# The order of the tasks in a two-layer convolution kernel, made anew

### Which function is being tuned?

```python
# layer 0, on gn(x)
pooled = reduce_window(x, 3x3) / 9
idx = (abs(pooled).sum(channels) * 100).astype(int32) % 1000
spatial_out = einsum(se_table[idx], se_proj_w) + se_proj_b      # a table row for every pixel
xf_lo = rfft2(x)[:, :, :16, :9]
mhf_out = irfft2(einsum(xf_lo, mhf_w)) + mhf_bias
spectral_out = irfft2(xf_lo * fw * sp_table[idx2])              # idx2 from the mean magnitude
a, b, c = softmax(gate(mean(mhf_out)))
y = a * spatial_out + b * mhf_out + c * spectral_out + skip(x)
yn = layernorm over the image(y)
x1 = x + y + mlp_w2 @ gelu(mlp_w1 @ yn)
# layer 1
out = x1 + x1 + conv3x3(sign(batchnorm(gn(x1))), sign(weight) * alpha)
```

### What does the change do?

The string `WHOLE_STEP` is replaced. It holds the same tasks. Nothing else in the kernel differs: each task issues the same instructions and waits as before, in another place of its engine's order. The start of the table, the part around `load` 0 to 3, and its end:

```diff
 WHOLE_STEP = """
-stats.8 stats.9 stats.10 gather.0 stats.11 up.0 stats.12 stats.13 y.0 stats.14 spread.0 up.1 down.0 up.2
-stats.15 gather.1 down.1 hot.0 gn_parts.0 up.3 y.1 down.2 down.3 up.4 gn_sums.0 spread.1 waves.0 gn.0 down.4
-up.5 waves_end.0 y_out.0 y_out.1 norm.0 down.5 up.6 pair.1 y.2 gather.3 hot.1 up.7 norm.1 gather.4 gather.6
+gather.0 spread.0 stats.8 stats.9 stats.10 stats.11 stats.12 gather.1 y.0 y.1 stats.13 stats.14 up.0 stats.15
+up.1 down.0 up.2 gn_parts.0 gather.3 down.1 down.2 waves.0 up.3 hot.0 gn_sums.0 waves_end.0 down.3 y_out.0
+y_out.1 up.4 pair.1 gn.0 down.4 gather.4 spread.1 up.5 hot.1 y.2 up.6 down.5 y.3 norm.0 norm.1 norm.2 down.6
...
-dft1.1 y_out.2 turn.3 box.0 gather.9 norm.6 y_out.3 norm.7 dft1.2 turn.4 load.0 turn.5 dft1.3 box.1 pair.2
...
+turn.5 norm.9 norm.10 dft1.4 turn.6 box.2 y.4 hash.0 turn.7 spread.2 dft1.5 norm.11 gather.7 dft1.6 waves.2
+hash.1 load.0 box.3 waves_end.2 norm.12 y_out.4 hash.2 box.4 turn.8 dft1.7 hash.3 box.5 box.6 hash.4 y_out.5
...
+box.7 hash.5 waves_end.3 box.8 hash.6 y_out.6 hot.4 turn.12 norm.15 dft1.11 box.9 spread.3 load.1 hash.7
...
-box.15 hot.5 up.8 hash.14 hash.15 load.1 y_end.8 gather.15 t2.0 later_stats.3 up.9 index.0 waves.4 down.8
-hot.6 waves_end.4 y_out.8 up.10 down.9 index_turn.0 y_out.9 dft2.0 pair.5 up.11 magnitude.0 y.11 mix.0 hot.7
...
+later_stats.3 gather.10 hash.10 box.12 hash.11 y.9 box.13 hot.5 dft1.13 late_lines.0 dft1.14 dft1.15 y_end.8
+hash.12 hash.13 box.14 up.8 waves.4 box.15 waves_end.4 y_out.8 hot.6 hash.14 up.9 hash.15 t2.0 index.0 down.8
+y_out.9 up.10 later_stats.4 pair.5 index_turn.0 down.9 y.11 hot.7 gather.12 later_stats.5 dft2.0 later_stats.6
...
-gate_hidden.0 down.13 waves_end.6 y_out.12 y_out.13 up.14 gate_weights.0 pair.7 hot.9 y.14 up.15 y.15 coef.0
-down.14 y_end.14 coef_turn.0 waves.7 down.15 waves_end.7 y_out.14 load.3 y_out.15 inverse.0 x1_sum.0
-later_stats.6 skip.0 ln.0 later_stats.7 reload.0 lines.0
+up.13 gate_hidden.0 waves.6 down.12 waves_end.6 y_out.12 y_out.13 gate_weights.0 hot.9 up.14 pair.7 y.14
+down.13 coef.0 up.15 y_end.14 down.14 y.15 coef_turn.0 waves.7 waves_end.7 load.3 down.15 y_out.14 y_out.15
+inverse.0 skip.0 x1_sum.0 ln.0 reload.0 lines.0
```

More of the change, by code:

```diff
@@ L66 @@
 WHOLE_STEP = """
-stats.8 stats.9 stats.10 gather.0 stats.11 up.0 stats.12 stats.13 y.0 stats.14 spread.0 up.1 down.0 up.2
-stats.15 gather.1 down.1 hot.0 gn_parts.0 up.3 y.1 down.2 down.3 up.4 gn_sums.0 spread.1 waves.0 gn.0 down.4
-up.5 waves_end.0 y_out.0 y_out.1 norm.0 down.5 up.6 pair.1 y.2 gather.3 hot.1 up.7 norm.1 gather.4 gather.6
-y.3 down.6 norm.2 down.7 norm.3 y_end.2 norm.4 norm.5 turn.0 turn.1 waves.1 dft1.0 turn.2 gather.7 waves_end.1
-dft1.1 y_out.2 turn.3 box.0 gather.9 norm.6 y_out.3 norm.7 dft1.2 turn.4 load.0 turn.5 dft1.3 box.1 pair.2
@@ L72 @@
[L72 to L76, removed]
@@ L77 @@
-y_out.6 box.13 y_out.7 dft1.12 hash.12 pair.4 dft1.13 later_stats.2 dft1.14 y.8 dft1.15 hash.13 y.9 box.14
-box.15 hot.5 up.8 hash.14 hash.15 load.1 y_end.8 gather.15 t2.0 later_stats.3 up.9 index.0 waves.4 down.8
-hot.6 waves_end.4 y_out.8 up.10 down.9 index_turn.0 y_out.9 dft2.0 pair.5 up.11 magnitude.0 y.11 mix.0 hot.7
-spread.4 down.10 y.10 magnitude_sum.0 y_end.11 up.12 waves.5 later_stats.4 down.11 waves_end.5 hot.8 mix.1
-y_out.10 later_stats.5 down.12 y_out.11 mix.2 pair.6 y.12 mod.0 y.13 load.2 up.13 gate_mean.0 waves.6
@@ new lines @@
+norm.3 up.7 gather.6 y_end.2 waves.1 down.7 hot.2 waves_end.1 y_out.2 y_out.3 turn.0 turn.1 norm.4 pair.2
+dft1.0 turn.2 turn.3 dft1.1 y.5 norm.5 dft1.2 box.0 dft1.3 norm.6 turn.4 norm.7 box.1 norm.8 hot.3 y_end.5
+turn.5 norm.9 norm.10 dft1.4 turn.6 box.2 y.4 hash.0 turn.7 spread.2 dft1.5 norm.11 gather.7 dft1.6 waves.2
+hash.1 load.0 box.3 waves_end.2 norm.12 y_out.4 hash.2 box.4 turn.8 dft1.7 hash.3 box.5 box.6 hash.4 y_out.5
+turn.9 pair.3 y.6 dft1.8 turn.10 y.7 turn.11 dft1.9 norm.13 later_stats.0 waves.3 norm.14 gather.9 dft1.10
@@ new lines @@
+box.7 hash.5 waves_end.3 box.8 hash.6 y_out.6 hot.4 turn.12 norm.15 dft1.11 box.9 spread.3 load.1 hash.7
+y_out.7 turn.13 later_stats.1 turn.14 dft1.12 box.10 hash.8 hash.9 later_stats.2 pair.4 turn.15 box.11 y.8
+later_stats.3 gather.10 hash.10 box.12 hash.11 y.9 box.13 hot.5 dft1.13 late_lines.0 dft1.14 dft1.15 y_end.8
+hash.12 hash.13 box.14 up.8 waves.4 box.15 waves_end.4 y_out.8 hot.6 hash.14 up.9 hash.15 t2.0 index.0 down.8
+y_out.9 up.10 later_stats.4 pair.5 index_turn.0 down.9 y.11 hot.7 gather.12 later_stats.5 dft2.0 later_stats.6
@@ L85 @@
+gather.13 y.10 magnitude.0 up.11 spread.4 y_end.11 mix.0 hot.8 waves.5 magnitude_sum.0 down.10 waves_end.5
+mix.1 y_out.10 y_out.11 pair.6 mix.2 gather.15 up.12 load.2 mod.0 y.12 gate_mean.0 y.13 later_stats.7 down.11
+up.13 gate_hidden.0 waves.6 down.12 waves_end.6 y_out.12 y_out.13 gate_weights.0 hot.9 up.14 pair.7 y.14
+down.13 coef.0 up.15 y_end.14 down.14 y.15 coef_turn.0 waves.7 waves_end.7 load.3 down.15 y_out.14 y_out.15
+inverse.0 skip.0 x1_sum.0 ln.0 reload.0 lines.0
 """
```

### What did one profiled run look like?

One profiled execution on the slowest core, in us unless ns is written; L12 is line 12 of the kernel. 1 busy time (PEld: TensorE's weight loads), 2 busy tenths in 40 slices (PEclk: granted clock), 3 DMA queues, 4 the chain that ended last, 5 costly groups with the idle time before them and its releaser, 6 DMA issues.

```text
span 2721.3 us, 49794 instructions
## 1 busy us (share of the span) xinstructions
PE 2318.9 (85%) x17210; PEld 1014.3 (37%) x17210; DVE 2287.0 (84%) x5131; ACT 1359.2 (50%) x2213; POOL 1452.0 (53%) x1428
## 2 busy tenths in 40 slices
PE   4588989898989898898989898989898855888877
PEld 2243434343434343434334343434343312333333
DVE  6578989898989898989889898989888677877877
ACT  3134354545444545353535353535353338877875
POOL 0477776767676666767676766676767600000000
PEclk9699989999999999999999999999999987999999
DMA  9146474756574756566665756565645323999999
GB/s 225 49 90 162 114 178 112 178 122 164 122 169 120 166 122 162 137 153 143 145 153 135 160 132 160 133 162 142 154 106 125 73 56 105 297 295 289 301 297 270
DMA packets 593477, 433.96 MB, mean 159 GB/s; under 512 B 126909, under 2 KB 520125, under 8 KB 585933
## 3 DMA queue, kind: packets, MB, share of 16 engines
q1 hardware_dynamic: 547661, 384.55, 54.1%
q0 software_dynamic: 45568, 46.23, 9.0%
HBM read 285.10 MB, written 145.50 MB: 158 GB/s over the span
## 4 chain that ended last, share of the span: by engine, by line
PE 46%; DMA 20%; DVE 14%; issue 6%; ACT 6%; SPq 3%; ACTq 0%; DVEq 0%
PE p_y L654 7%; DMA xs<-x_dram 6%; DMA turns<-waves_dram 4%; PE p_misc L748 4%; DMA x_ring<-in_x 4%; PE p_up L670 4%; PE p_down L680 4%; PE p_y L645 4%; PE p_box L748 4%; PE p_y L633 3%; DMA out<-xs 3%; PE p_turn L789 2%; DVE arena L1162 2%; PE p_up L760 2%; PE p_turn L742 2%
## 5 line engine op out<-in xcount | busy, mean ns | idle before, releaser
L591 POOL DMA_INDIRECT gathered<-table_dram,index x1408 | 1433.5, 1018 | 558.5 <-issue 416.8
L872 ACT ACTIVATE arena<-p_up,fold 128x512 f32<-128x512 f32 x512 | 370.3, 774 | 603.2 <-PE p_up L670 601.0
L670 PE MATMUL p_up<-arena,params 64*128 64x512 f32 x1024 | 321.0, 706 | 76.3 <-DVE fold L1123 48.4
L654 PE MATMUL p_y<-arena 125*64 125x512 f16 x2560 | 310.0, 383 | 22.4 <-DVE arena L1162 22.3
L1162 DVE TENSOR_SCALAR arena<-arena,consts 125x1024 f16<-125x1024 f16 x640 | 269.6, 482 | 28.9 <-PE p_y L654 15.0
L880 ACT ACTIVATE arena<-p_y,weights 128x512 f32<-128x512 f32 x256 | 167.9, 691 | 231.9 <-PE p_y L645 230.7
L848 PE MATMUL p_y<-arena,turns 128*128 128x512 bf16 x768 | 198.5, 412 | 62.8 <-DVE xs L1346 47.2
L963 ACT ACTIVATE turns<-xs,lines 128x512 f32<-128x512 f32 x256 | 205.0, 801 | 77.4 <-DMA xs<-x_dram 74.3
L1083 DVE SCALAR_TENSOR_TENSOR x_ring<-x_ring,params,arena 128x512 f32<-128x512 f32 x256 | 188.7, 739 | 64.0 <-DMA x_ring<-in_x 63.8
L680 PE MATMUL p_down<-arena,params 128*64 128x512 f32 x768 | 231.4, 654 | 8.8 <-ACT arena L872 3.0
L654 PEld LDWEIGHTS p_y<-arena 125*64 125x64 f16 x2560 | 141.3, 110 | 207.4 <-issue 73.5
(11 more groups left out here) (267 smaller groups left out, 3273.1 us busy)
## 6 DMA issues: line engine op xcount, KB each, us to landing
xs<-in_x SPq DMA_DIRECT2D x128, 512.0 KB, 7.4
x_ring<-in_x SPq DMA_DIRECT2D x512, 128.0 KB
out<-xs SPq DMA_DIRECT2D x128, 512.0 KB, 7.6
xs<-x_dram SPq DMA_DIRECT2D x56, 1024.0 KB, 9.3
x_dram<-x_ring SPq DMA_DIRECT2D x112, 256.0 KB
x_dram<-x_ring SPq DMA_DIRECT2D x224, 128.0 KB
gathered<-table_dram,index POOLq DMA_INDIRECT x1408
arena<-index_dram SPq DMA_DIRECT2D x80, 250.0 KB
```

What stands on the lines that cost most here:

```text
L591: pool.indirect_dma_start(out=gathered[:, slot, r ^ q % 2, :], out_offset=None, in_=table_dram, in_offset=bass.IndirectOffsetOnAxis(ap=ind ...
L654: last = nc.tensor.matmul(p_y[q % 2][place(q, t), :], tabs[:, part, k, :], chosen[:, :, t, :], start=False, stop=False, skip_group_check=True)
L670: nc.tensor.matmul(p_up[half][:, :], par("up")[rows_h, :], y[rows_h, quad_cols(q)], start=True, stop=True).then_inc(s_up, 1)
L872: nc.scalar.activation(hidden[:, q % 2, half, :], p_up[half][:, :], ACT.Gelu, bias=fold[:, 3:4], scale=fold[:, 2:3]).then_inc(s_hidden, 1)
```

### What were the times without the change?

| | before |
|---|---|
| median of three runs | 2715.54 us (2705.9 to 2720.35) |
| the profiled execution | 2723.11 us, span 2721.3 us |
| TensorE matmuls busy | 2318.9 us (85%) |
| VectorE busy | 2287.0 us (84%) |
| ScalarE busy | 1359.2 us (50%) |
| GpSimd busy | 1452.0 us (53%) |
| mean granted TensorE clock | 0.946 |

### Did it help?

Change in run time: +0.36%.

| | before | after |
|---|---|---|
| median | 2718.74 us (20 runs, 2705.9 to 2727.03) | 2728.25 us (20 runs, 2719.0 to 2743.38) |
| ratio to before | | 1.0036, 95% interval 1.0023 to 1.005 |
| the profiled execution | 2723.11 us, span 2721.3 us | 2731.17 us, span 2729.4 us |
| mean of 11 steps in the middle | 131.99 us | 132.44 us |
| VectorE waits, 11 steps | 107.8 us | 110.9 us |

The kernel became slower by 0.36%, some 9.5 us. The steps are taken from the profiled executions and counted here from one `ln` to the one 11 steps later: 495.59 to 1947.52 us in before, 496.88 to 1953.70 us in after. Sums "in 11 steps" come from the lists of waits of these stretches. TensorE's mean granted clock was 0.96 in both, and its matmuls took 1319.12 us in before and 1321.17 us in after, so the clock doesn't tell the two apart.

The account below looks back on a forecast made before the run. VectorE, the tighter engine in layer 0's steps, was taken as the bound, with at most about 15 us a step to win. Of 1.9 us a step 1.4 us counted, 22 us in 16 steps: 2693 us, between 2650 and 2740 us.

Parts of the forecast that it names:

- the forecast's sum: Layer 0's 16 steps: 1.4 us counted of 1.9 us a step, 22 us in all, giving 2693 us.
- they should fit into the wait. That is 1.9 us a step: At the turn of the step, stats.12, 13 and 14 move into up.0's 4.5 us wait for x_ring, saving 1.9 us.
- load.1 no longer stands just ahead of t2, which may give a few tenths more: In layer 0's steps, moving load.1 from just ahead of t2 may win a few tenths of a us a step.
- The caveat on `waves.0`: waves.0, now ahead of up.3, can give back the few tenths from load.1's move if its lines land late.
- The rival: y.1 ahead of up.0: TensorE stands for late gathered rows, 2 us a step net, 2747 us; chance of slower 0.23.

### Why was the prediction wrong?

The forecast was 2693 us, 22 us faster; the kernel became 9.5 us slower (ratio 1.0036).

**The main cause.** The new table lets SyncE issue the 1 MB load of a later image (`load.1`) ahead of four small transfers (`late_lines`, 72 KB each) that TensorE needs soon after, in the task `waves.4`. TensorE then stood 15.0 us in 11 steps at the matmul for them, just ahead of the last box sum (`box.15`), for which VectorE's last hash waits. With these transfers put ahead of the load and nothing else moved, the new table took 0.9935 of the time of the old one in place of 1.0036: about 27 us, more than the whole loss. With the load for `later_stats.0` also put back early it took 0.9902. A gain near the forecast's 22 us is thus there in the new order without this fault of its queue; which waits it comes from the runs don't divide, so that the sizes are alike is no support for the forecast's sum.

**The step that failed** is "they should fit into the wait. That is 1.9 us a step", taken as time won. The forecast said that three statistics ahead of `up.0` fill a part of the 4.5 us wait for x_ring. They do: moved alone, in the old table, they cut this wait from 49.5 to 29.3 us in 11 steps, 1.8 us a step. But the kernel took 0.9998 of the time of before (0.998 to 1.0017). VectorE came sooner to the next task that needs a transfer, the comparison of `hot.0`, and waited 18.4 us in 11 steps for its indices, where it had waited 0.4 us. Work moved into a wait wins only if what stands behind the wait is ready earlier as well; here the next transfer was issued no earlier. TensorE's matmuls also took 10.9 us more in these 11 steps, at a mean clock of 0.95 instead of 0.96. The second thing that the sum left out is the main cause above: it put the cost of the new places of the loads at nothing.

**The queue elsewhere.** "load.1 no longer stands just ahead of t2, which may give a few tenths more" was right and too small: TensorE's wait for t2, the read-back of the stored waves, fell from 15.9 us in 11 steps to nothing, 1.4 us a step. What the forecast didn't ask is what load.1 now stands ahead of, though the diff shows it. The same holds for `load.0`, 22 places later and now only shortly ahead of `later_stats.0`: VectorE waited 18.8 us in 11 steps for it. This second wait cost nothing on top while the first was there: with `load.0` early again and the lines still late the ratio was 1.0042, with TensorE's wait for lines up from 15.0 to 35.9 us. The one wait hid the other. And it did more: right behind it TensorE ran 5 us at a granted clock of 0.50 in 8 of the 11 steps, where with `load.0` late that clock was 1.00 in 10 of 11, and its matmuls took 1332.55 us instead of 1321.17 us.

The Trainium skill, DMA: Bandwidth & Descriptors, section Queues, rings and completion order, says that on each DMA engine the descriptors of a ring are consumed in order, though a later one may finish its write before an earlier one. By that rule small transfers start behind a large one issued ahead of them. The trace of the new table fits: the lines behind the load, issued from 1358.72 us on, were awaited until 1370.91 us, 12.2 us later. The rule gives no time, and the order alone doesn't set it: in the old table with the same order nothing waited for them 9.9 us after the first issue.

**The caveat on `waves.0`** ("can give them back if its lines land late") named the right kind of loss and the wrong half of the lines. At `waves.0` in the new head they were in time: it ran at 1305.31 us in one step without a wait for them. In all 11 steps TensorE waited for lines 11 times, each time at `waves.4`.

**The rival** had the right sign for another reason. It said that `y.1` ahead of `up.0` would make TensorE stand for rows that GpSimd fetches. It didn't: TensorE's waits in the 11 steps name no gathered rows. In the step looked at, the transposes of the first two quads' rows ran at 1291.04 us, inside the wait for the layernorm, and `up.0` started at 1294.16 us, as soon as its factors were ready.

**What stays open.** The old table with the load and behind it the lines lost nothing (ratio 0.9974), so the order of the two is not a fault everywhere. Nor was the time to `waves.4` shorter in the new table: without the wait for them it would have run 10.4 to 11.0 us after the first of the four issues, while in the old one it ran after 9.9 to 10.6 us and found the data. What differs is that in the new one the store of a quarter of the waves (`dft1.11`) and a hot quad's indices (`spread.3`) are issued right ahead of the load, and that the four issues take 7.1 to 8.3 us instead of 4.1 to 5.5 us; no run moved these alone. TensorE's clock is open as well. It went with the waits: with the lines first, TensorE's matmuls took 9.4 us less in 11 steps, of the 17.5 us that these steps became shorter, and no run kept the clock fixed. It can't be the whole: with the lines first and `load.0` early the median granted clock of the runs was 0.946, and 0.945 for the old table beside them, at a ratio of 0.9902.

The two profiled executions differ by only 1.8 us up to the last image's statistics and by 6.3 us behind them, in layer 1, whose instructions are the same. That part took 476.7 to 486.7 us in the eight profiles of this case, with no relation to the table. So the loss of 9.5 us rests on the 20 runs of each kernel and not on this pair of profiles, whose 11 steps in the middle differ by 4.9 us in all.

### What carries over to other kernels?

Read a reordering by its DMA queue first: for each large transfer that moved, write down which small one now stands behind it and how long before its use. A wait that becomes shorter has won time only if the task behind it has its own data earlier too. When several waits share a step, removing one can show nothing; remove the one that holds both engines, then measure the other again. And look at TensorE's granted clock right behind a wait that grew: the wait can cost more than its own length.

### What did the runs show of the hardware that wasn't expected?

Issuing is slowed too, not only landing: four transfers of 72 KB took 1.65 us to issue with only the 144 KB store of the waves ahead, 4.26 us right behind a 1 MB load in the old table, and 7.62 us in the new one, where a 144 KB store and a 250 KB broadcast were just ahead as well. SyncE can issue its next transfers only behind them: the store of the last waves went out at 1366.38 us, right at their end. Behind waits of 3.2 to 3.6 us at `waves.4`, with `load.0` early, TensorE was granted 0.50 of its clock for the next 5 us in 8 steps of 11 (two steps with waits of 2.4 and 3.2 us kept 1.00, one had 0.67); behind the waits of 1.1 to 1.7 us of the new table it was granted 1.00 each time, and 0.66 behind its one wait of 2.1 us. And layer 1, bound by its transfers at some 290 GB/s, varied by 10 us between profiled executions with the same instructions.
